# A cross-attention chain on eight cores: key halves added by GpSimd in the first layer, GELU and the attended high part taken twice from PSUM, first stacks moved in halves, a new order

**Trace summary.** The page is one execution under the profiler, slowest core; times in us unless marked ns, Lnnn a source line. Parts: engine busy times, 40 slices in busy tenths (PEclk is TensorE's granted clock), DMA queues, the critical chain, the costliest instruction groups (busy, mean ns, idle before and its releaser), DMA issues.

```text
span 622.0 us, 12034 instructions; the slowest of 8 cores (613.8 to 622.0 us)
## 1 busy us (share of the span) xinstructions
PE 571.5 (92%) x4600; PEld 436.5 (70%) x4600; DVE 359.1 (58%) x846; ACT 359.2 (58%) x647; POOL 291.7 (47%) x269
## 2 busy tenths in 40 slices
PE   3699999999999998989998989999999979999994
PEld 2555656576677666778886666899998967777763
DVE  3176676676674354245365478753853247666877
ACT  5545567577866577546635736563433437775670
POOL 4710244265255116895413663543942124784463
PEclk9659999999999999999996999999999979999998
DMA  6893126029223534784666485062422322600001
GB/s 131 183 262 99 42 77 146 18 86 177 67 82 95 141 76 150 238 212 149 172 170 197 122 199 173 22 179 69 152 69 60 111 59 104 150 22 1 1 18 51
DMA packets 36760, 70.50 MB, mean 113 GB/s; under 512 B 6764, under 2 KB 8640, under 8 KB 35424
## 3 DMA queue, kind: packets, MB, share of 16 engines
q1 hardware_dynamic: 34544, 57.94, 35.5%
q10 hardware_dynamic: 2160, 11.80, 5.6%
HBM read 51.22 MB, written 16.25 MB: 108 GB/s over the span
## 4 chain that ended last, share of the span: by engine, by line
PE 68%; ACT 9%; DMA 8%; POOL 7%; issue 3%; DVE 2%; SPq 2%; DVEq 0%; ACTq 0%
PE jobs L292 18%; PE attended L719 14%; PE scores_t L686 9%; PE scores L640 8%; PE scores_t L292 7%; PE scores L292 4%; PE attended L292 4%; ACT probs L897 3%; DMA weights_a_raw<-w_wq 3%; PE scores_t L681 2%; PE scores_t L659 2%; DMA key_stack<-bounce 2%; DMA query_stack<-bounce 1%; DVE minus_max L1115 1%; DMA mask_bytes<-key_mask 1%
## 5 line engine op out<-in xcount | busy, mean ns | idle before, releaser
L897 ACT ACTIVATE probs<-scores_t 128x512 f32<-128x512 f32 x256 | 146.3, 599 | 90.0 <-PE scores_t L686 84.4
L1115 DVE TENSOR_REDUCE minus_max<-scores 128x1 fp32r<-128x512 f32 (+1 forms) x192 | 126.9, 686 | 89.3 <-PE scores L640 88.5
L640 PE MATMUL scores<-key_stack,query_stack 97*128 97x512 f32 (+2 forms) x384 | 113.4, 356 | 7.4 <-DVE minus_max L1115 3.7
L686 PE MATMUL scores_t<-query_stack,key_stack 101*128 101x256 f32 (+1 forms) x512 | 111.7, 304 | 6.6 <-ACT probs L897 3.9
L686 PEld LDWEIGHTS scores_t<-query_stack,key_stack 101*128 101x128 f32 (+1 forms) x512 | 87.9, 194 | 42.3 <-ACT probs L897 14.9
L640 PEld LDWEIGHTS scores<-key_stack,query_stack 97*128 97x128 f32 (+1 forms) x384 | 66.6, 198 | 29.7 <-DVE minus_max L1115 15.9
L719 PE MATMUL attended<-probs,values 128*32 128x256 f32 x1024 | 69.6, 390 | 2.8 <-ACT probs L897 2.5
L1105 DVE CUSTOM_DVE_ANT_0 scores<-scores,mask_clamped 128x256 f32<-128x256 f32 x128 | 51.5, 449 | 28.8 <-PE scores L640 28.3
L1399 POOL TENSOR_TENSOR natural<-natural 128x512 fp32r<-128x512 f32 (+1 forms) x28 | 35.1, 1253 | 59.4 <-ACT natural L960 43.9
L1414 POOL TENSOR_TENSOR probs_halved<-probs 128x512 f32<-128x512 f32 x32 | 41.2, 1296 | 31.3 <-PE attended L719 21.4
L719 PE MATMUL attended<-probs,ones 128*32 128x256 f32 x768 | 52.0, 389 | 0.0
(11 more groups left out here) (186 smaller groups left out, 1016.6 us busy)
## 6 DMA issues: line engine op xcount, KB each, us to landing
bounce<-natural SPq DMA_DIRECT2D x28, 512.0 KB, 3.6
query_stack<-bounce SPq DMA_DIRECT2D x48, 256.0 KB, 5.1
key_stack<-bounce SPq DMA_DIRECT2D x24, 256.0 KB, 5.4
ff_chunk_raw<-w_fc SPq DMA_DIRECT2D x16, 256.0 KB, 3.5
ff_chunk_raw<-w_proj SPq DMA_DIRECT2D x16, 256.0 KB, 3.4
key_stack<-bounce SPq DMA_DIRECT2D x24, 128.0 KB, 4.7
ctx_raw<-ctx SPq DMA_DIRECT2D x4, 512.0 KB, 4.7
weights_b_raw<-w_wk ACTq DMA_DIRECT2D x2, 1024.0 KB, 6.4
```

Source lines behind the costliest of these rows:

```text
L640: last = pe.matmul(SB[:, n % 2, i * layer.keys:(i + 1) * layer.keys], stack_q(u, depth, qt, q0 + i * P, P), keys, start=True, stop=True)
L686: last = pe.matmul(bank[:, kk * TOK:(kk + 1) * TOK], KS[0:layer.depth, par, blk, (k % 2) * P:(k % 2 + 1) * P], stack_q(u, layer.depth, qt, ...
L897: act.activation(PR[:, steps[u, s] % 2, j, :], AB[:, v % 2, :], ACT.Exp, scale=layer.scale).then_inc(act_done, 1)
L1115: dve.tensor_reduce(dst, src, AX.X, ALU.max, negate=True).then_inc(maxima_done, 1)
```

**Timings so far.**

| | us |
|---|---|
| median of 3 runs | 630.17 (626.74 to 630.71) |
| the profiled execution, its time | 624.0 |
| its span, slowest core | 622.0 (cores 613.8 to 622.0) |
| TensorE busy | 571.5 (92%) |
| VectorE, ScalarE busy | 359.1, 359.2 (58% each) |
| GpSimd busy | 291.7 (47%) |
| first-layer steps, about | 31 to 192 |
| feed-forward part, about | 393 to 498 |
| busy in 160 to 176 (first layer), PE, DVE, ACT, POOL | 16.00, 12.60, 13.07, 5.11 |
| busy in 420 to 440 (feed-forward), PE, DVE, ACT, POOL | 20.00, 8.32, 6.85, 9.98 |

**Computes.**

```python
# layer 0 (channels 256, 512 queries, 512 keys, 16 heads): first and second moment of the values
attn = softmax(einsum('bhqd,bhdk->bhqk', q * scale, k))
mean = einsum('bhqk,bhkd->bhqd', attn, v)
ex2 = einsum('bhqk,bhkd->bhqd', attn, v * v)
std = sqrt(relu(ex2 - mean * mean))
x = (instance_norm(x) * std + mean) * mask
# layer 1 (256 keys, 16 heads)
a = layer_norm(ctx) * gamma + beta
out = softmax((x @ Wq.T) (a @ Wk.T).T * scale) @ (a @ Wv.T)
x = x + tanh(gate) * (out @ Wo.T)
# layer 2 (256 keys, 16 heads), then the feed-forward part, inner width 2048
x = x + attention(layer_norm(x), ctx) @ cproj_w + cproj_b
y = gelu(layer_norm(x) @ fc_w + fc_b, approximate=True)
x = x + y @ proj_w + proj_b
# layer 3 (256 keys, 32 query heads of width 16, 8 key heads)
x = layer_norm(attention(x, ctx) @ Wo + bo + x) * gamma + beta
```

**Change tried.**

- In the first layer every second step (s odd) has its two key halves added, in two operations of two heads each, into one of two new tiles; the sums then take half the matmuls. In the last layer the add is also two separately placed operations. All are on GpSimd ("PP"); a form for VectorE is written too and is not used by this plan.
- ScalarE takes GELU twice from PSUM, once with a float32r result (high part) and once with a float32 result; VectorE's copy goes.
- VectorE multiplies the attended product twice, once for the high part; its copy goes.
- The low parts of the first unit's keys and queries are on VectorE in place of GpSimd.
- The first unit's K and Q are stored to the bounce buffer in two halves of partitions, and stacked in two halves of heads; the first four steps wait for the first half alone.
- PLAN and EVENTS have new numbers throughout.

```diff
--- before.py
+++ after.py
@@ -40,7 +40,7 @@
         self.depth = ROW1 + 1 + rows
         self.scale = scale
         self.ahead = row_steps + 1
-        self.halved = name == 3
+        self.halved = name in (0, 3)
 
 
 L0 = Layer(0, DM, 8, 2, 2, 2, 4, 1, 0.25)
@@ -101,116 +101,117 @@
 
 
 PLAN = {
-    0: dict(at=7.4838, lead=10.58, rows=1.69, attend=[5.4, 6.83], normal=[4.7879, 7.5842, 9.136]),
-    1: dict(at=42.43, lead=10.47, rows=0.45, attend=[4.02, 6.1033], normal=[1.7719, 3.5722, 3.91]),
...
-    8: dict(at=456.9708, lead=6.6744, rows=1.5119, attend=[6.5848, 6.5858], normal=[2.47, 3.82, 4.607], halve=2.8802, fill=(1, 3)),
+    0: dict(at=-9.7106, lead=10.58, rows=1.69, attend=[5.4, 6.7782], normal=[5.9123, 7.8424, 8.9041], halve=[2.5, 4.3316], on="PP"),
+    1: dict(at=25.2743, lead=10.5355, rows=0.2217, attend=[3.9501, 6.1033], normal=[2.4884, 3.5434, 3.91], halve=[2.6439, 5.1992], on="PP"),
...
+    8: dict(at=487.5693, lead=6.6744, rows=1.5264, attend=[6.9913, 6.9923], normal=[2.5626, 4.5398, 4.5976], halve=[3.059, 3.1288], on="PP", fill=(1, 3)),
 }
 
 
 EVENTS = [
...
-    (-86.235, "ctx_load", 0), (-85.789, "x", 0), (-85.69, "WL", "w0"), (-81.405, "WS", "w0", 1), (-74.4659, "mask_load", 0),
-    (-73.4796, "onehot", 0, 0), (-67.5514, "stacks", 0), (-66.793, "split_ctx", 0), (-52.7664, "consts", 0), (-51.6583, "WS", "w0", 0),
-    (-50.6653, "onehot", 0, 1), (-50.3297, "split_x", 0), (-47.9769, "onehot", 0, 3), (-47.0042, "onehot", 0, 2), (-42.5653, "norm_mask", 0),
-    (-39.119, "J", 0, "K"), (-38.717, "J", 0, "Q"), (-37.7242, "stacks", 1), (-35.0727, "norm0", 0), (-28.3946, "ones", 1),
-    (-27.2688, "onehot", 1, 0), (-25.2955, "stack", 0, "K"), (-25.1836, "WS", "w0", 2), (-24.5496, "J", 0, "V"), (-20.2331, "onehot", 1, 2),
...
-    (341.1639, "fc", 0, 0), (341.4859, "J", 7, "O0"), (342.2432, "gelu", 0, 0), (343.2849, "FS", 0, 2), (343.4387, "P", 7, "O1"),
...
+    (-106.9558, "ctx_load", 0), (-104.5377, "WL", "w0"), (-100.2635, "WS", "w0", 1), (-99.3744, "split_ctx", 0), (-93.9905, "x", 0),
+    (-86.3111, "stacks", 0), (-85.4257, "consts", 0), (-85.2262, "mask_load", 0), (-73.7395, "stacks", 1), (-63.1644, "WS", "w0", 0),
+    (-54.7231, "onehot", 0, 1), (-54.1108, "norm_mask", 0), (-53.8105, "onehot", 0, 3), (-53.567, "onehot", 0, 2), (-53.4637, "onehot", 0, 0),
+    (-51.0646, "split_x", 0), (-49.3366, "J", 0, "K"), (-49.3241, "J", 0, "Q"), (-44.4913, "norm0", 0), (-42.0526, "onehot", 1, 0),
+    (-38.4584, "WS", "w0", 2), (-38.2438, "store_rest", "K"), (-36.7221, "ones", 1), (-35.3639, "first_stack", "K"),
+    (-33.3563, "first_stack", "Q"), (-33.3063, "mask", 0), (-32.7327, "J", 0, "V"), (-32.4791, "stack", 0, "K"),
+    (-31.7315, "store_rest", "Q"), (-29.7697, "onehot", 1, 2), (-28.2872, "onehot", 1, 1), (-28.058, "J", 1, "K"), (-26.7484, "onehot", 1, 3),
+    (-26.2786, "stack", 0, "Q"), (-20.512, "J", 1, "Q"), (-19.43, "WL", "k1"), (-15.494, "norm_sum", 0, 0), (-15.0149, "norm_sum", 0, 1),
...
+    (349.9826, "gelu", 0, 0), (350.1416, "FS", 1, 0), (350.1425, "fc", 0, 0), (350.2169, "P", 7, "O1"), (360.1743, "gelu", 0, 1),
...
 ]
 
 
@@ -229,8 +230,9 @@
             for j in range(4):
                 put(p["at"] + 4 * s + j - p["lead"], ("S", u, s, j))
                 put(p["at"] + 4 * s + j + 0.2, ("T", u, s, j))
-            if layer.halved:
-                put(p["at"] + 4 * s + p["halve"], ("B", u, s))
+            if layer.halved and (layer.name or s % 2 == 1):
+                for half in range(2):
+                    put(p["at"] + 4 * s + p["halve"][half], ("B", u, s, half))
             for part in range(2):
                 put(p["at"] + 4 * s + p["attend"][part], ("A", u, s, part))
         for g in range(layer.groups):
@@ -372,11 +375,12 @@
     last_t = {u: banks["T", u, x[0].steps - 1, 3] for u, x in enumerate(UNITS)}
     first_s_after_ff = min(n for op, n in scores.items() if op[0] > FF_AFTER)
     first_step_after_ff = min(n for op, n in steps.items() if op[0] > FF_AFTER)
-    step_before = dict(zip(list(halves)[1:], halves))
+    halved_steps = list(dict.fromkeys(key[0:2] for key in halves))
+    step_before = dict(zip(halved_steps[1:], halved_steps))
     step_at = {n: key for key, n in steps.items()}
     first_group_after_ff = min(n for op, n in groups.items() if op[0] > FF_AFTER)
 
-    low_on_dve = [(8, job) for job in ("XT0", "XT1", "Q0", "Q1")]
+    low_on_dve = [(0, job) for job in "KQ"] + [(8, job) for job in ("XT0", "XT1", "Q0", "Q1")]
     low_on_pool = [key for key in sorted(splits, key=splits.get) if key not in low_on_dve]
     low_count = {key: n + 1 for keys in (low_on_dve, low_on_pool) for n, key in enumerate(keys)}
     fc_banks = [max(banks["fc", 0, m], banks["fc", 1, m]) + 1 for m in range(HT)]
@@ -418,7 +422,7 @@
     CH = pl.new("ctx_split_high", [P, 1024], F32R)
     MSQ = pl.new("mean_squares", [P, DM], F32, r8_at + 4096)
     QM8 = pl.new("query_mask_bytes", [P, DM], U8, r8_at + 4096)
-    PS = pl.new("probs_halved", [P, 4, TOK], F32, xn_at)
+    PS = [pl.new(f"probs_halved{n}", [P, 4, TOK], F32, place) for n, place in enumerate((xn_at, as_at + 4096))]
     PS3 = pl.new("probs_halved_3", [P, 4, TOK], F32, c_at)
     NM3 = pl.new("minus_max_3", [P, 2, 2, 2, P], F32R, xn_at)
     BV = pl.new("value_bias", [P, DM], F32)
@@ -599,9 +604,16 @@
             return ctx, ctx
         return X[:, {6: 0, 7: 1, "f0": 0, "f1": 1}[which]], XN[:, nat_slot[which]]
 
-    def halved_probs(u):
-
-        return PS3 if u > FF_AFTER else PS
+    def halved_probs(u, s):
+
+        return PS3 if u > FF_AFTER else PS[steps[u, s] // 2 % 2]
+
+    def halves_free(u, s):
+
+        before = step_before.get((u, s))
+        if u <= FF_AFTER:
+            before = step_before.get(before)
+        return av_done, steps[before] + 1 if before in steps else 0
 
     def stack_moves(u, job):
 
@@ -626,7 +638,7 @@
 
                 layer = UNITS[u][0]
                 n = scores[u, s, j]
-                if j == 0 and s in {0: (0,), 3: (0, 1)}.get(layer.name, (0, 2)):
+                if j == 0 and s in {0: (0,) if u else (0, 4), 3: (0, 1)}.get(layer.name, (0, 2)):
                     stacks_ready(u, s)
                 wait(pe, maxima_done, n - 1)
                 if n < first_s_after_ff + 2 and u > FF_AFTER:
@@ -704,18 +716,20 @@
                     elif s == 0:
                         for job in value_jobs(u):
                             pe.wait_ge(*job_freed(u, job))
-                elif layer.halved:
-                    pe.wait_ge(halved, halves[u, s] + 1)
+                elif (u, s, 0) in halves:
+                    for half in range(2):
+                        who, n = halves[u, s, half]
+                        pe.wait_ge(halved[who], n + 1)
                 side = 16 * (1 - s % 2) if layer.name == 3 else 0
                 ones = ONES3[:, side:side + 32] if layer.name == 3 else ONES[:, :]
                 width = {0: TOK, 3: 272}.get(layer.name, DM)
                 vals = V[:, par, 0:width * layer.keys // P].rearrange("p (k n) -> p k n", n=width)
-                parts = 1 if part and layer.halved else 2
+                parts = 1 if part and (u, s, 0) in halves else 2
                 for kk in range(parts):
                     for c in range(4):
                         head, k0 = transposed(layer, s, c)[2:]
                         lhs = ones if part else vals[:, k0 + kk, 32 * head + side:32 * head + side + 32]
-                        rhs = halved_probs(u)[:, c, :] if parts == 1 else PR[:, par_step, c, kk * TOK:(kk + 1) * TOK]
+                        rhs = halved_probs(u, s)[:, c, :] if parts == 1 else PR[:, par_step, c, kk * TOK:(kk + 1) * TOK]
                         last = pe.matmul(OB[32 * c:32 * c + 32, g % 2, (1 - part) * TOK:(2 - part) * TOK], lhs, rhs,
                                          start=s % layer.out_steps == 0 and kk == 0 and part == 0,
                                          stop=s % layer.out_steps == layer.out_steps - 1 and kk == parts - 1 and part == 1,
@@ -846,7 +860,11 @@
 
                 name = UNITS[u][0].name
                 half = s // 2 if name in (1, 2) else 0
-                for job in {0: ("K", "Q"), 3: ("K0", "Q0") if s == 0 else ("Q1",)}.get(name, (f"K{half}", f"Q{half}")):
+                if u == 0 and s == 0:
+                    pe.wait_ge(first_moved["K"], 16 * 6)
+                    pe.wait_ge(first_moved["Q"], 16 * 3)
+                for job in {0: ("K", "Q") if u or s else (), 3: ("K0", "Q0") if s == 0 else ("Q1",)
+                            }.get(name, (f"K{half}", f"Q{half}")):
                     pe.wait_ge(*stack_moves(u, job))
                 if s:
                     return
@@ -885,9 +903,11 @@
                 layer, v = UNITS[u][0], banks["T", u, s, j]
                 if j == 0 and steps[u, s] > 1:
                     before = step_at[steps[u, s] - 2]
-                    if before in halves:
+                    if before in halved_steps:
```

(107 more changed lines are left out.)

50 lines of the change are left out of this document (24 added, 26 removed), and 133 rows, old and new, of the table EVENTS.

**Forecast.** TensorE was taken to bound the first layer and the feed-forward part. Halving 6.5, start 3 and the rest 1 summed to 10.5 us less, so about 619.5 us, 8 times in 10 between 611 and 630.

**Outcome.** The kernel now needs 0.55% more time.

The changed kernel takes 632.58 us (median of 20 runs; 629.6 for the kernel before beside it). The ratio to the kernel before is 1.0055, with a 95% interval of 1.0029 to 1.0082: slightly slower, about 3.5 us, where about 10 us less were forecast. The profiled execution took 629.51 us, its slowest core 627.7 us.

The account below looks back on a forecast made before the run.

Parts of the forecast that it names:

- TensorE sets the pace in the first layer, and fewer matmuls are fewer us: First layer, 48 to 192 us: TensorE busy almost throughout; halving the sums in 16 steps takes 8.6 us off it.
- GpSimd has room and two result tiles give slack, so 6 to 7 us are gained: First layer: GpSimd, busy 5.11 of 16 us, takes 41 us of adds; 6 to 7 of 8.6 us gained, rest lost waiting.
- strongest way to the other side: First layer: adds awaiting exponentials hold up GpSimd's low parts; 16 steps each 0.5 us later, no start gain: 638 us.
- Halved first transfers give 3 us at the start: Start: with half the bytes, the 12 us before the first score shorten by about 3 us; extra SyncE issues take some back.
- The feed-forward part gains nothing from the second GELU: Feed-forward part: TensorE busy 20.00 of 20 us, so dropping VectorE's copy gains nothing and ScalarE's second GELU costs nothing.
- The new order is worth 0, plus or minus 4 us: Elsewhere in the kernel: the changed order of operations was set at 0, plus or minus 4 us.

**Why the prediction was wrong.**

**The main cause.** The kernel became 0.55% slower (0.29 to 0.82%) because the halving adds of the first layer were put into GpSimd's in-order list, and in four of the sixteen halved steps they stand there among work that waits or is waited for. In front of the halved sums TensorE stood 5.8 to 7.9 us for an add of GpSimd (6.8 in the mean of the eight cores), nearly all of it in these four steps. The first layer's time at half clock rose from 5.9 to 15.7 us. With the halving left out in those four steps alone, the first layer fell from 189.2 to 183.4 us and the kernel took 626.1 us, ratio 0.9977 (0.9952 to 1.0003) in place of 1.0055 (1.0029 to 1.0082). With no halving in the first layer at all, it took 628.9 us, ratio 1.0001 (0.9964 to 1.0038). By the traces, one execution of each kernel, the four steps cost 5.8 us and the other twelve gain 3.3, so the sixteen together cost 2.5 us where 6.5 were forecast as gained. The start cost 1.2 us (39.3 against 38.1) where 3 were forecast as gained. The rest of the change takes another 4.1 us in the first layer, against 2.5 us less in the later layers, which is no more than these differ between kernels with the same order there.

**TensorE sets the pace in the first layer, and fewer matmuls are fewer us.** Right, as far as the traces go, where nothing else steps in: twelve halved steps were 3.3 us better than none, a gain that the intervals of the whole kernels don't show apart. The size was too large. The prediction took 8.6 us for sixteen steps, 0.54 each. In the chain of waits at full clock, a step's sums fall from 1.00 us for 16 records to 0.57 us for 8, so 0.43 us a step, 6.9 us in all, and of the 5.2 us that this gives for twelve steps 3.3 were seen.

**GpSimd has room and two result tiles give slack, so 6 to 7 us are gained.** This is the step that failed. The room was read from a busy share, 5.11 of 16 us. What counts is where the add stands in the engine's order. In the third of the first layer's four attention units (unit 2), at its step 1, the two adds of one step were split around a variance that stood still for 3.13 us; in the program it waits there for gathers. The second add came 8 us after the first. The result tiles don't help there: what is late is the add, not a free tile. The prediction did name GpSimd's in-order list as its strongest way to the other side, at 638 us, but the other way round, with adds that hold up the work behind them; slower by over 1% had a chance of 0.09. In the changed kernel it was the adds that were held up. The form named came only when the adds were moved together.

**What such a wait costs was priced without the clock.** At two of the four steps the gap, 1.7 to 2.5 us long, was followed by 3.4 to 10.2 us at a granted clock of 0.50, the lower of the two levels (1.2 in place of 2.4 GHz), on nearly every core; on one core a gap of 2.4 us had none behind it. In such a stretch 16 records of a step's sums or values took 1.86 us in place of 1.00. The Trainium skill, TensorE: Matmul & The Clock Gate, Part 1, describes a clock with these two levels that falls when the array was idle; the trace agrees in the two levels and in that the fall came behind idle time, with 1.77 busy of 4 us before it. Half of 9.8 us more at half clock is 4.9 us of lost matmul time. So it makes up most of the reason why TensorE's busy time in the first layer fell only from 177.8 to 177.1 us while its work fell by 6.9; 1.3 us of it stay unexplained.

**The obvious repair was no repair.** With the second add put right behind the first in GpSimd's list, the waits for adds nearly went (0.2 us), and the kernel was no faster: ratio 1.011 (1.0055 to 1.0164) from three executions, and 1.0042 (1.0007 to 1.0077) with the clearing of a key stack moved as well, against 1.0049 with that move alone. The adds then held up a 0.72 us statistics operation. VectorE stood 3.97 us for it, the row maxima behind it came late, and TensorE stood 2.48 us. So the stretch is a crossing of several chains on one in-order engine, and putting the adds together moves the wait and does not remove it. A third place for the second add was not tried, nor an add on VectorE.

**Halved first transfers give 3 us at the start.** Wrong, in the sum and in the step. The prediction took the whole 12 us from the first stack transfer to the first score as time of the transfers. TensorE was busy with projections in most of it, and stood only 0.1 to 1.8 us for the score (0.8 in the mean of the eight cores; on six of them it ended with the transfer of queries). In the changed kernel this wait is gone on every core, so the halved transfers had no more than that to give. The first score came at 32.1 us in place of 29.8 (medians of the cores). The new order runs the clearing of the second key stack on GpSimd (3.51 us) beside VectorE's cast of ctx, which took 3.09 us in place of 0.69 on one core, and ended 0.55 us behind the clearing. With the clearing moved behind the casts the first score came at 28.8 us. So all of the start's changes but the clearing are worth 1.0 us, where the prediction took 3, and the clearing cost 3.3. That kernel as a whole was at 1.0049 (1.0017 to 1.0082): the sooner start did not show at the end.

**The feed-forward part gains nothing from the second GELU.** Right: 99.5 us from first to last GELU before and after. ScalarE's further 15.3 us and VectorE's missing copies are hidden behind TensorE.

**The new order is worth 0, plus or minus 4 us.** The first layer without halving took 186.7 us against 182.6 before, so 4.1 us more, 3.8 of it in unit 2; the later layers (units 4 to 9) took 2.5 us less in the changed kernel, which is no more than they differ between kernels with the same order there (394.4 to 397.4 us). The net is inside the range given, and without halving the whole kernel was at 1.0001. Which move costs unit 2 its time stays open. Without halving, TensorE stands there 0.8 us for a row maximum on every core, and 3.4 to 6.8 us at half clock follow on five of the eight. An earlier normalisation of ctx was suspected. With twelve halved steps two cores still had this wait in front of their scores; with the normalisation put back as well none had, yet unit 2 took 48.1 us against 47.0. A wait of 1.3 to 3.1 us for the transfer of a key stack stood there on five cores. The attended product taken twice was not measured by itself.

**What to carry to other kernels.**

An engine's busy share says how much work it can take, not when it can take it: before giving a critical result to a helper engine, look at what stands in front of it in that engine's order, and what will stand behind it. Halve only the steps where the add does not stand among work that waits; here, by the traces, twelve of sixteen gained 3.3 us and four lost 5.8. Before shortening a transfer, look at how long TensorE stands for it, and not at how long it is under way; here that was 0.8 us of 12. Price a wait of TensorE with the lower clock that may follow it, which cost here 4.9 us beside 7.4 us of gaps.

**What the hardware showed.**

- A cast of VectorE from SBUF to SBUF (128x1024, float32 to float32r) took 3.09 us beside a 3.51 us memset of GpSimd and 0.69 us without it, and ended 0.55 us after the memset. On each of the eight cores one such cast ran into this memset, took 1.78 to 4.09 us and ended 0.55 us after it.
- A two-input subtraction of VectorE (128x512, both inputs in SBUF) kept its 0.69 us beside memsets in the changed kernel, also where it began after the memset, and took 1.20 us beside a two-input multiplication of GpSimd, on all eight cores. In the kernel before, one of the same shape took 1.38 us beside the clearing of the second key stack, on all eight cores. What decides between the two cases of a memset isn't shown. The Trainium skill, GPSIMD Engine Reference, Specifications, says that GpSimd's SBUF interfaces are shared with VectorE, with contention for instructions in a 2-port perf mode or with two SBUF inputs. The slower subtractions agree, and so does the cast if it ran in such a mode, which no row here shows. The subtractions that kept 0.69 us beside a memset do not, and there the measurement decides.
- A gap of 1.7 to 2.5 us at the same step was followed by 3.4 us at half clock on seven cores and by 10.2 us on one, in the same execution of the same program, so the cost of a gap differs from core to core. A gap of 0.8 us was followed by 3.4 to 6.8 us at half clock on five of eight cores, in the kernel without halving, and by none on three.
